# Moving the halo work, the shares' transfer and the relative products of a fused feed-forward and attention kernel

### What does this kernel compute?

```python
x = x + 0.5 * ffn(layernorm(x), ...)      # 8 experts, top 2 of the softmax of x @ gate_w.T, and a shared SwiGLU
x = x + attn(layernorm(x), ...)           # 16 heads of 8, relative position logits
x = x + 0.5 * ffn(layernorm(x), ...)      # the same weights again

def attn(x):
    q, k, v = split(x @ qkv_w.T + qkv_b)
    logits = q @ k.T / sqrt(8)
    pos = rel_pos_logits(q, rel_emb)      # -1e8 where |query - key| > 99
    return softmax(logits + pos) @ v @ proj_w.T + proj_b
def ffn(x):
    y = sum(comb[:, e:e+1] * (silu(x @ w1[e]) * (x @ w3[e])) @ w2[e] for e in range(8))
    return y + (silu(x @ sw1) * (x @ sw3)) @ sw2
```

### What does the change do?

- The halo rows' projection, its two selections and its values move from rounds of job 1 to the passage behind it: projection and values before the own rows are turned, one selection before and one behind the projections of k and q. The high and low parts get a ring of three instead of two. ScalarE copies the second half of the halo selection, which VectorE did.
- Fillers in that passage go from 12, 4 and 9 to 3 and 3.
- The second selection of q and the load of the exponential's table go behind the first four dots.
- The far rows' selections and all relative products of the first query tile come one round sooner.
- On SyncE's queue the fourth write of the first tile goes ahead of its first read.
- The lines of the shares of job 0 are turned in round 10 instead of 5, and SyncE issues their write and their read instead of ScalarE (rounds 6 and 9).

```diff
--- before.py
+++ after.py
@@ -79,8 +79,7 @@
 GATES_AT = [1, 16, 0]
 GATING_AT = [{1: (1,), 2: (2, 3, 4), 3: (5, 6)}, {17: (1, 2), 18: (3, 4), 19: (5, 6)}, {0: (1, 2, 3), 1: (4, 5, 6)}]
 SPREAD_AT = [(6,), (22,), (5,)]
-LINES_AT = [5, NU + 2, 5]
-LINES_OUT_AT, LINES_IN_AT = 6, 9
+LINES_AT = [10, NU + 2, 5]
 BY_LINES = [(1,), (1,), (1,)]
 
 
@@ -89,7 +88,7 @@
 PAD = P
 ROW = H * WIN
 CHUNK = 4 * WIN
-QUEUE = [(0, 0), (0, 1), (0, 2), (1, 0), (0, 3), (1, 1), (1, 2), (1, 3), (0, 4), (0, 5), (0, 6), (0, 7), (1, 4), (1, 5), (1, 6), (1, 7)]
+QUEUE = [(0, 0), (0, 1), (0, 2), (0, 3), (1, 0), (1, 1), (1, 2), (1, 3), (0, 4), (0, 5), (0, 6), (0, 7), (1, 4), (1, 5), (1, 6), (1, 7)]
 
 KEYS = [(max(0, qt * P - HALO), min(NK, (qt + 1) * P + HALO) - max(0, qt * P - HALO)) for qt in range(QT)]
 BAND_AT = [ROW * qt for qt in range(QT + 1)]
@@ -102,6 +101,7 @@
 FILLS = [sum((k0 > 0) + (k0 + count < KEY_TILES[qt] * P) for qt, (k0, count) in enumerate(KEYS[:n + 1])) for n in range(QT)]
 
 VW = 32
+HI_RING = 3
 
 SMALL_WIDTHS = (E, 2, 2, E * E, 4)
 SMALL_AT = [sum(SMALL_WIDTHS[:i]) for i in range(len(SMALL_WIDTHS) + 1)]
@@ -155,8 +155,6 @@
                     steps.append(("spread", k, SPREAD[4 * group + i - start]))
             if i == LINES_AT[k]:
                 steps.append(("lines", k))
-        if j == 0:
-            steps += [("lines_out",)] * (u == LINES_OUT_AT) + [("lines_in",)] * (u == LINES_IN_AT)
         for ahead in (5, 3, 1, 0):
             if 0 <= i - DOWN_LAG + ahead < len(jobs) * NU:
                 down_j, down_u = jobs[(i - DOWN_LAG + ahead) // NU], (i - DOWN_LAG + ahead) % NU
@@ -198,7 +196,7 @@
     for g in range(GROUPS + 2):
         if g < GROUPS:
             n = ROWS_OF_HEADS * g
-            steps += [("dot", n + i) for i in range(ROWS_OF_HEADS)]
+            steps += [("dot", n + i) for i in range(ROWS_OF_HEADS)] + [("pick", "q", 1), ("function", 1)] * (g == 0)
             steps += [("score", n), ("score", n + 1), ("low", n), ("low", n + 1), ("score", n + 2), ("score", n + 3), ("low", n + 2),
                       ("low", n + 3)]
             steps += {0: [("v", 1), ("warm", 8, COOL_BANK)], 1: [("fill", 1)], 2: [("xb",)]}.get(g, [])
@@ -242,9 +240,8 @@
     put((end - 1, ("drain", 0)), (end, ("back", 0)), *[(end, ("add", 0, t)) for t in AFAR + (HALO_TILE,)],
         *[(end, ("stat", 2, t)) for t in NORMS[2]], (end, ("variance", 2)), (end + 3, ("rsqrt", 2)),
         (end + 2, ("scale", 2)), (end + 4, ("turned", 0)), (end + 5, ("proj", "afar")),
-        (end + 7, ("pick", "afar", 0)), (end + 7, ("pick", "afar", 1)))
-    put(*[(end + 8 + m // 2, ("piece", m)) for m in range(PAIRS)])
-    put((end + 12, ("proj", "halo")), (end + 16, ("pick", "halo", 0)), (end + 17, ("pick", "halo", 1)), (end + 18, ("v", 0)))
+        (end + 6, ("pick", "afar", 0)), (end + 6, ("pick", "afar", 1)))
+    put(*[(end + 7 + m // 2, ("piece", m)) for m in range(PAIRS)])
     for i in range(2 * NU, 2 * NU + DOWN_LAG):
         rounds[i].append(("warm", 1, DOT_BANK, 2 * NU - 3))
     steps += sum(rounds, [])
@@ -253,8 +250,9 @@
     steps += [("piece", m) for m in range(PAIRS + 2, 2 * PAIRS)]
     for n, t in ((3, 0), (4, 1)):
         steps += [("add", 1, t), ("stat", n, t), ("variance", n), ("rsqrt", n)]
-    steps += [("warm", 12, DOT_BANK), ("scale", 3), ("scale", 4), ("turned", 1), ("warm", 4, DOT_BANK), ("proj", "k"), ("proj", "q"), ("function", 1), ("warm", 9, DOT_BANK)]
-    steps += [("pick", what, half) for half in range(2) for what in ("k", "q")]
+    steps += [("scale", 3), ("scale", 4), ("proj", "halo"), ("v", 0), ("warm", 3, DOT_BANK), ("turned", 1), ("pick", "halo", 0),
+              ("proj", "k"), ("proj", "q"), ("pick", "halo", 1), ("warm", 3, DOT_BANK)]
+    steps += [("pick", "k", 0), ("pick", "q", 0), ("pick", "k", 1)]
     steps += head_steps()
     return steps + sum(ffn_rounds(2), []) + [("drain", 2), ("back", 2)] + [("add", 2, t) for t in JOBS[2]]
 
@@ -270,7 +268,7 @@
 MISC_KINDS = ("flip", "gates", "spread", "lines", "back", "turned", "proj", "pick", "v", "piece")
 MISC = [step for step in in_order(*MISC_KINDS) if step != ("flip", 5) and not (step[0] == "piece" and step[1] >= PAIRS)]
 COMBS, JOINS, PROJS, PICKS, ADDS = (in_order(kind) for kind in ("spread", "join", "proj", "pick", "add"))
-PICK_BY_VECTOR = {"afar": 0, "halo": 1, "q": 0, "k": 1}
+PICK_BY_VECTOR = {"afar": (0, 0), "halo": (1, 0), "q": (0, 0), "k": (1, 1)}
 UP_BANK, Y_BANK, MISC_BANK, MISC_BANKS = 0, 4, 5, 3
 
 
@@ -376,7 +374,7 @@
         g = work[:, 0:G_RING, :]; gc = work[:, G_RING:, :]
         yT = sb("yT", [P, max(WIDTH)])
 
-        hi = sb("hi", [P, 2, NQ], F32R); lo = sb("lo", [P, 2, NQ], F32R)
+        hi = sb("hi", [P, HI_RING, NQ], F32R); lo = sb("lo", [P, HI_RING, NQ], F32R)
         q = sb("q", [P, NJ, NQ], F32R); k = sb("k", [P, NJ, NK], F32R)
         v = sb("v", [P, 3, H, VW])
 
@@ -514,8 +512,8 @@
 
         def picked(what, half):
 
-            by_vector = PICK_BY_VECTOR[what]
-            before = [step for step in PICKS[:PICKS.index(("pick", what, half)) + 1] if PICK_BY_VECTOR[step[1]] == by_vector]
+            by_vector = PICK_BY_VECTOR[what][half]
+            before = [step for step in PICKS[:PICKS.index(("pick", what, half)) + 1] if PICK_BY_VECTOR[step[1]][step[2]] == by_vector]
             return s_picked[by_vector], len(before)
 
         def piece_bank(m):
@@ -592,9 +590,10 @@
                 c0 = BAND_AT[qt] + j * CHUNK
                 sp.dma_start(band[:, c0:c0 + CHUNK], src).then_inc(s_band[n], 16)
 
-            lines_out(sp, 1)
-            for group in BY_LINES[1]:
-                shares_in(sp, 1, group)
+            for j in (0, 1):
+                lines_out(sp, j)
+                for group in BY_LINES[j]:
+                    shares_in(sp, j, group)
             sp.wait_ge(s_pad, 2)
             for back, n in QUEUE:
                 (write_rows, read_rows)[back](n)
@@ -794,14 +793,14 @@
                 n = PROJS.index(("proj", what))
                 w = projected_from(what).shape[-1]
                 bias = bqk[:, 0:1] if what in ("q", "afar") else bks[:, 0:1]
-                if n >= 2:
-                    dve.wait_ge(s_pick, 2 * (n - 1))
+                if n >= HI_RING:
+                    dve.wait_ge(s_pick, 2 * (n - HI_RING + 1))
                 dve.wait_ge(s_hi, n + 1)
-                nc.vector.scalar_tensor_tensor(lo[:, n % 2, 0:w], bank[:, misc_bank("proj", what), 0:w], bias,
-                                               hi[:, n % 2, 0:w].bitcast(F32), ALU.add, ALU.subtract).then_inc(s_lo, 1)
+                nc.vector.scalar_tensor_tensor(lo[:, n % HI_RING, 0:w], bank[:, misc_bank("proj", what), 0:w], bias,
+                                               hi[:, n % HI_RING, 0:w].bitcast(F32), ALU.add, ALU.subtract).then_inc(s_lo, 1)
 
             def pick(what, half):
-                if PICK_BY_VECTOR[what]:
+                if PICK_BY_VECTOR[what][half]:
                     dve.wait_ge(s_pick, PICKS.index(("pick", what, half)) + 1)
                     nc.vector.tensor_scalar(*picked_move(what, half), 1.0, None, ALU.mult).then_inc(s_picked[1], 1)
 
@@ -990,14 +989,14 @@
                 if n == 0:
                     act.wait_ge(s_bias, 1)
                     act.wait_ge(s_small, 16)
-                if n >= 2:
-                    act.wait_ge(s_pick, 2 * (n - 1))
+                if n >= HI_RING:
+                    act.wait_ge(s_pick, 2 * (n - HI_RING + 1))
                 act.wait_ge(s_p, n + 1)
-                nc.scalar.activation(hi[:, n % 2, 0:w], bank[:, misc_bank("proj", what), 0:w], ACT.Identity,
+                nc.scalar.activation(hi[:, n % HI_RING, 0:w], bank[:, misc_bank("proj", what), 0:w], ACT.Identity,
                                      bias=bqk[:, 0:1] if what in ("q", "afar") else bks[:, 0:1]).then_inc(s_hi, 1)
 
             def pick(what, half):
-                if not PICK_BY_VECTOR[what]:
+                if not PICK_BY_VECTOR[what][half]:
                     act.wait_ge(s_pick, PICKS.index(("pick", what, half)) + 1)
                     nc.scalar.copy(*picked_move(what, half)).then_inc(s_picked[0], 1)
 
@@ -1044,11 +1043,6 @@
             for kind, *i in STEPS:
                 if kind in steps:
                     steps[kind](*i)
-                if kind == "lines_out":
-                    lines_out(act, 0)
-                if kind == "lines_in":
-                    for group in BY_LINES[0]:
-                        shares_in(act, 0, group)
 
         @block.tensor
         def _(pe):
@@ -1189,8 +1183,8 @@
                 pe.wait_ge(s_lo, n + 1)
                 for a in range(2):
                     out, of = bank[:, b, a * w:(a + 1) * w], pick_of[:, int(what in ("k", "halo")), 2 * half + a]
-                    mm(out, of[:, 0, :], hi[:, n % 2, 0:w], start=True, stop=False)
-                    ins = mm(out, of[:, 1, :], lo[:, n % 2, 0:w], start=False, stop=True)
```

(2 more changed lines are left out.)

### What does the profiler show before the change?

The page is one execution under the profiler, slowest core; times in us unless marked ns, Lnnn a source line. Parts: engine busy times, 40 slices in busy tenths (PEclk is TensorE's granted clock), DMA queues, the critical chain, the costliest instruction groups (busy, mean ns, idle before and its releaser), DMA issues.

```text
span 160.1 us, 3327 instructions; the slowest of 8 cores (159.5 to 160.1 us)
## 1 busy us (share of the span) xinstructions
PE 151.3 (95%) x1083; PEld 128.1 (80%) x1083; DVE 90.3 (56%) x284; ACT 87.1 (54%) x219; POOL 84.0 (53%) x114
## 2 busy tenths in 40 slices
PE   7898899999999998999999999999999899999991
PEld 7897788888888787999995787656776799999970
DVE  1349665666998368345442359888853393334321
ACT  3375575587554744586423683547694455443410
POOL 4573399999657947545650203744320107568650
PEclk9999999999999999999999999999999999999999
DMA  4899997300000030009597999993000000600001
GB/s 83 211 297 316 337 350 244 105 2 4 2 0 0 29 108 0 0 41 414 99 374 219 295 381 235 232 266 147 0 6 0 0 0 8 131 0 4 0 0 33
DMA packets 7556, 19.90 MB, mean 124 GB/s; under 512 B 828, under 2 KB 3700, under 8 KB 7412
## 3 DMA queue, kind: packets, MB, share of 16 engines
q1 hardware_dynamic: 6976, 18.95, 38.3%
q10 hardware_dynamic: 564, 0.74, 1.6%
HBM read 14.16 MB, written 5.53 MB: 123 GB/s over the span
## 4 chain that ended last, share of the span: by engine, by line
PE 88%; DVE 6%; ACT 2%; issue 2%; POOL 0%; DVEq 0%; POOLq 0%; ACTq 0%
PE bank L1158 22%; PE bank L1116 12%; PE bank L1120 11%; PE bank L1117 11%; PE bank L1251 7%; PE bank L1275 5%; PE bank L1079 4%; PE bank L1071 3%; PE bank L1217 2%; PE bank L1238 2%; PE bank L1135 2%; DVE xn L709 1%; PE bank L1192 1%; PE bank L1193 1%; PE bank L1183 1%
## 5 line engine op out<-in xcount | busy, mean ns | idle before, releaser
L644 POOL TENSOR_TENSOR g<-g,weight 128x256 f32<-128x256 f32 (+1 forms) x66 | 53.8, 832 | 31.2 <-PE bank L1158 10.6
L1116 PE MATMUL bank<-xhi,w_hi 128*128 128x256 f32 (+1 forms) x144 | 54.5, 378 | 1.1 <-ACT xhi L906 1.0
L927 ACT ACTIVATE th<-bank 128x256 f32<-128x256 f32 (+1 forms) x72 | 29.6, 412 | 37.2 <-PE bank L1120 35.9
L783 DVE TENSOR_TENSOR g<-th,bank 128x256 f32<-128x256 f32 (+1 forms) x66 | 29.5, 453 | 33.1 <-ACT th L927 31.1
L1158 PE MATMUL bank<-g,w 128*128 128x256 f32 (+1 forms) x144 | 46.5, 411 | 0.0
L1120 PE MATMUL bank<-xlo,w_hi 128*128 128x256 f32 (+1 forms) x144 | 42.7, 296 | 0.0
L1117 PE MATMUL bank<-xhi,w_lo 128*128 128x256 f32 (+1 forms) x144 | 42.6, 296 | 0.0
L1116 PEld LDWEIGHTS bank<-xhi,w_hi 128*128 128x128 f32 x144 | 26.8, 186 | 5.6 <-issue 1.1
L1117 PEld LDWEIGHTS bank<-xhi,w_lo 128*128 128x128 f32 x144 | 26.9, 187 | 3.2 <-issue 0.2
L1120 PEld LDWEIGHTS bank<-xlo,w_hi 128*128 128x128 f32 x144 | 26.8, 186 | 0.3 <-DVE xlo L715 0.3
L1158 PEld LDWEIGHTS bank<-g,w 128*128 128x128 f32 x144 | 22.7, 189 | 1.5 <-issue 0.6
(11 more groups left out here) (119 smaller groups left out, 205.0 us busy)
## 6 DMA issues: line engine op xcount, KB each, us to landing
rel_rows<-band SPq DMA_DIRECT2D x8, 656.0 KB, 7.1
band<-rel_rows SPq DMA_DIRECT2D x8, 656.0 KB, 7.0
band<-w_in SPq DMA_DIRECT2D x4, 384.0 KB, 7.7
sc<-pick_in SPq DMA_DIRECT2D x1, 1024.0 KB, 14.9
weight<-shares SPq DMA_DIRECT2D x2, 512.0 KB, 4.8
w<-w_in SPq DMA_DIRECT2D x2, 384.0 KB, 9.6
weight<-shares ACTq DMA_DIRECT2D x1, 712.0 KB, 6.6
band<-w_in SPq DMA_DIRECT2D x1, 512.0 KB, 10.6
```

What stands on the lines that cost most here:

```text
L644: nc.gpsimd.tensor_tensor(gc[0:m, at, 0:w], g[0:m, n % G_RING, 0:w], weight[0:m, UNITS[u][0][0], 0:w], ALU.mult).then_inc(s_gc, 1)
L783: nc.vector.tensor_tensor(to, th[0:m, n % TH_RING, 0:w], h3, ALU.mult).then_inc(s_g, 1)
L927: nc.scalar.activation(th[0:m, n % TH_RING, 0:w], bank[0:m, b1, c1:c1 + w], ACT.Silu).then_inc(s_th, 1)
L1116: mm(out, hi_w[:, cols], hi_x, start=True, stop=False)
```

### How long did it take before?

| what | before |
|---|---|
| time, median of 3 runs | 162.09 us (162.08 to 162.24) |
| profiled execution, its own time | 161.92 us |
| its span on the slowest core (6) | 160.1 us |
| TensorE matmul busy | 151.3 us, 95% |
| VectorE / ScalarE / GpSimd busy | 56% / 54% / 53% |
| TensorE on the chain of waits | 88% |
| mean granted TensorE clock, cores | 0.993 to 1.000 of full speed |
| shares of job 0, read back on ScalarE's queue | issued at 24.11 us, 6.6 us to landing |
| mean DMA busy share, 28 to 32 us and after | 0.3, then 0 |

### Did it help?

Run time went down by 1.2%.

The changed kernel takes 160.24 us (median) against 162.29 us for the kernel before, timed beside it; the ratio is 0.9878 (95% interval 0.9835 to 0.992). That is about 2.0 us. The profiled execution took 160.23 us, with a span of 158.4 us on its slowest core, core 2, against 160.1 us. Executions in which one die ran longer at a lower granted clock are left out of the ratio.

The account below looks back on a forecast made before the run. TensorE was taken to bound the kernel. Halo work out of the rounds 1.4 us, plus 0.5 at the first dot, less 0.2 for waits, gave 1.7 us less: 160.4 us, in 159.6 to 161.7 us, faster with chance 0.84.

Parts of the forecast that it names:

- Halo work on TensorE's path: Rounds of the second feed-forward job: removing halo projection (0.20 us), first selection (0.37), second selection and values (0.8) saves about 1.4 us.
- In the passage it costs nothing: Passage to the heads: halo products reappear beside the normalisation, where twelve filler transposes go away, so they are charged nothing.
- Dropping the fillers: Passage to the heads: twelve filler transposes going away offset the halo products arriving there; no gain counted.
- Half a microsecond from the order before the first dot: First dot: with table load and fourth selection behind the first dots, it waits only for k and q copies; about 0.5 us.
- Transposing the shares' lines later: First job's shares, sent five rounds later: no gain in the sum, named only as a risk of landing late.
- The feared lateness: First job's shares land after GpSimd needs them at about 36 us; with one clock fall from fewer fillers, 162.8 us; slower 0.08.
- Relative products and writes sooner: Moving the relative products and the writes forward changes only slack; nothing in the sum.
- the selections' wait for their low part and for the first exponential: Far selection a round sooner may wait 0.2 us; table load may brush the first exponential; 0.2 us taken off together.

### Why was the prediction right, and which of its steps missed?

The prediction said 160.4 us, 1.7 us less than before; measured were 160.24 us, and about 2.0 us less. That the total is so near is partly luck. The terms that the prediction had add up to 0.91 us by the times between stages: 1.27 for the halo work and 0.16 at the first dot, less 0.17 behind that dot and less 0.35 for selections that came too soon. Another 1.01 us came from two places to which it gave nothing: 0.52 from the lines of the shares and 0.49 ahead of the transposes in the passage to the heads.

**The main cause of the outcome** is the halo rows' work leaving the rounds of the second feed-forward job for the passage behind it: 1.27 us of the 1.91 that the stages lost. With that work put back in the rounds, TensorE's time there grew by 1.27 us on every core, the same with six fillers (transposes whose result nobody reads) in the passage or with 25. With the 25 the whole kernel took 161.79 us instead of 160.24. The other 0.28 of these 1.55 us lie in the passage, where VectorE then starts the second normalised tile 0.36 us late. It does so neither in the kernel before nor in the changed one, and why stays open, so the 0.28 us are not counted for the halo work.

**Halo work on TensorE's path: right.** The prediction read 0.20 us for the projection and 0.37 us for the first selection off the chain of waits and estimated 0.8 us for the rest, 1.4 us in all. The rounds gave 1.27 us. The chain has 0.38 us for the second selection and 0.22 us for the values, so the estimated part was 0.2 us above its own rows, and the sum 0.1 us above what was measured.

**In the passage it costs nothing: right but for 0.08 us, and for more than the reason given.** The halo projection and values end before VectorE's second normalised tile is ready, and TensorE would have waited for it. From the second transpose to the first dot the changed kernel takes 4.80 us, and 4.72 without the halo selections. The halo products very likely also did the work of the fillers. With the halo work in the rounds and only six fillers left, TensorE was busy 0.87 us of the 2 us from 90 to 92 us on a core that kept its clock, and on two of eight cores the granted clock fell from 1.00 to 0.50, the 1.2 GHz level, until about 98 us. Those cores reached the first dot 1.5 to 1.6 us late, and the kernel took 163.33 us. With 25 fillers it fell on none. VectorE's late tile makes up 0.36 us of the longest gap there, 0.85 us, so the halo products' part in keeping the clock is not shown alone. The Trainium skill says in "TensorE: Matmul & The Clock Gate", section "What's actually happening", that the gate knows only half and full rate; the windows agree, with 0.50 and 1.00 and values between only where a stretch spans the switch.

**Dropping the fillers was given no gain: wrong.** The prediction set the twelve filler transposes that go away against the halo products and charged nothing for either. With twelve instead of three in the changed kernel, the first transpose of the passage came 0.98 us later, the first dot 0.49 us, and the kernel took 160.64 us instead of 160.24. In the kernel before they held the own rows' second transpose back too, but the 0.49 us that this transpose gained there is not theirs alone. Between the rounds and the fillers stand the relative products of the second query tile, which wait for ScalarE to copy the ones before. ScalarE's first such copy starts 0.80 us behind the first product before and 0.52 us in the changed kernel and in every variant of it, which brings the fillers and what follows 0.28 us forward. That leaves 0.21 us for the fillers, by subtraction. What makes ScalarE copy sooner stays open.

**Half a microsecond from the order before the first dot: wrong.** The prediction took 0.5 us for the fourth selection and the table load going behind the first dots. With both put back ahead of the dots, the kernel took 160.33 us against 160.24, and the stages of all cores add up to 146.53 against 146.56 us. The first dot gains 0.16 us, and the first product with v loses 0.17 us. The table load then ends right in front of the first exponential, and the transposes that feed it start 0.10 us later behind the fourth selection; which of the two costs more is not shown. The failed step was to read the load's end, just before the copy of q, as what held that copy. ScalarE was waiting for the copy's products anyway: in the kernel before the copy starts 0.31 us behind its last product, in the changed kernel, with no load ahead of it, 0.33 us. The prediction's own rows had that copy end at 95.33 us, only 0.36 us before the first dot. The Trainium skill, "ScalarE: Activation LUTs", section "What ACT_TABLE_LOAD costs", gives about 1283 ns for the load and 1380 ns for draining the engine at a switch. The trace agrees on the first figure, with 1.28 us. It shows no such drain here: the load starts 0.01 us after the copy ahead of it has ended and the next instruction starts 0.02 us behind it.

**Transposing the shares' lines later was priced at nothing: wrong, and worth 0.52 us.** The prediction looked at this part only as a risk, that the shares might land late. The gain could be read from the timeline of the kernel before: in round 5 TensorE reached the transpose of the lines before VectorE had finished the shares, and started it at 16.63 us, right after VectorE's last step at 16.29 to 16.48 us. In round 10 the shares have long been there. With the transpose put back in round 5 and the DMA issues left on SyncE, the first stage went back from 23.66 to 24.18 us, exactly that of the kernel before, and the kernel took 161.03 us. So it wasn't ScalarE's relief from two DMA issues. The feared lateness didn't come: the read of the shares was issued at 27.3 to 27.8 us and had landed by 34.3 us on every core, ahead of the 36 us at which the prediction had GpSimd need them, and the stage in which GpSimd uses them is as long as before (32.50 against 32.48 us).

**Relative products and writes sooner: called slack, and only half right.** For the selections' wait for their low part and for the first exponential the prediction took off 0.2 us together; they cost 0.35 us on every core, and 0.17 us. The slack was no slack, though. With selections and products a round later each core's way through job 1 is 0.35 us shorter, but on three cores VectorE's scores then wait 0.2, 1.1 and 1.3 us for the skewed rows, where the changed kernel waits nowhere, and two cores lose 0.31 and 0.46 us there; the kernel took 160.21 us against 160.24. In the changed kernel the DMA engines are busy throughout from 88 to 92 us, when these rows are written and read (mean share 0.98 to 1.02). The fourth write ahead of the first read was not tried alone.

Added up by stages: 0.52 for the lines, 1.27 for the halo work, less 0.35 for the early selections, 0.65 in the passage, less 0.17 behind the first dot, is 1.92 us, against 1.91 measured between the two traces. The passage's 0.65 are the 0.49 ahead of its transposes, read from the two traces, and the 0.16 of the order, which a run with the order put back shows; the other terms rest on such runs too.

### What carries over to other kernels?

On an engine that runs its instructions in order and bounds the kernel, look for every place where it meets a product before the other engine's input is ready, and move that product a few steps down if its result is not needed soon: 0.52 us came from one small transpose moved by five rounds. The converse holds too, as products moved up a round cost 0.35 us, though there they bought time for a transfer. Useful work makes better fillers than dummy transposes, for it keeps TensorE busy and frees the rounds; but the number of fillers has to match the wait, as nine too many cost 0.5 us, and with six and no halo work among them two cores fell to half clock. And put a long instruction's price at what waits for it, not at its length: the table load of 1.28 us stood in front of the copy of q and cost it nothing.

### What did the runs show of the hardware that was not expected?

- With the halo work in the rounds and six fillers, the granted TensorE clock fell to 0.50 within 0.5 us after an idle gap of 0.85 us (from the first transposed tile to the second), the longest in the passage. In the profiled execution it fell on two of eight cores that run the same instructions; on the other six the same gap left it at 1.00.
- Between cores at full clock and between separate runs the stages repeat to a few hundredths of a microsecond, with single exceptions of up to 0.36 us, so differences that medians of a few executions don't resolve could be placed to the stage.
- In the kernel before ScalarE's first copy of a late relative product starts 0.80 us behind that product, in the changed kernel and all its variants 0.52 us, on every core; the product and the copy are the same, and the cause stays open.
